# A vision tower on one core: the Mamba prologue spread over its neighbours, and the experts in plain fp32 on halves of the array

**Profile.** One profiled execution on the slowest core, in us unless ns is written; L12 is line 12 of the kernel. 1 busy time (PEld: TensorE's weight loads), 2 busy tenths in 40 slices (PEclk: granted clock), 3 DMA queues, 4 the chain that ended last, 5 costly groups with the idle time before them and its releaser, 6 DMA issues.

```text
span 588.3 us, 6107 instructions
## 1 busy us (share of the span) xinstructions
PE 450.5 (77%) x1768; PEld 246.9 (42%) x1768; DVE 442.4 (75%) x534; ACT 297.5 (51%) x414; POOL 268.4 (46%) x157
## 2 busy tenths in 40 slices
PE   3997983955978778878787499997766389999920
PEld 1443432312423323333332396684565356656620
DVE  5899996288999999999998552215466658767666
ACT  2776664375455555455553112113413179989821
POOL 2679765005688887688888200000020025545500
PEclk9999896665999999899999655568555589999965
DMA  7631123223200000000000300000000000000001
GB/s 260 218 73 47 45 81 90 85 84 89 81 18 0 0 1 0 0 0 1 1 0 1 73 0 1 1 1 0 1 0 2 0 0 2 0 0 0 0 1 36
DMA packets 26401, 19.03 MB, mean 32 GB/s; under 512 B 6343, under 2 KB 24072, under 8 KB 25992
## 3 DMA queue, kind: packets, MB, share of 16 engines
q1 hardware_dynamic: 26088, 18.19, 10.7%
q10 hardware_dynamic: 288, 0.52, 0.2%
HBM read 9.27 MB, written 0.52 MB: 17 GB/s over the span
## 4 chain that ended last, share of the span: by engine, by line
DVE 33%; issue 31%; PE 13%; POOL 12%; ACT 9%; DMA 1%; SPq 0%; POOLq 0%; DVEq 0%; ACTq 0%
DVE arena L1162 8%; DVE scanbufs L1162 8%; POOL hx L428 7%; DVE ps L1153 6%; ACT arena L552 5%; POOL arena L356 3%; PE ps L810 2%; PE ps L679 2%; PE ps L690 2%; PE ps L750 2%; PE ps L715 1%; DVE arena L1071 1%; PE ps L720 1%; PE ps L746 1%; DVE arena L1148 1%
## 5 line engine op out<-in xcount | busy, mean ns | idle before, releaser
L552 ACT ACTIVATE arena<-arena,Aneg 128x1008 f32<-128x1008 f32 x64 | 72.6, 1137 | 80.6 <-DVE scanbufs L1162 40.4
L403 POOL TENSOR_TENSOR arena<-scanbufs,arena 128x1024 f32<-128x1024 f32 x32 | 74.8, 2360 | 56.3 <-DVE arena L1162 39.2
L428 POOL TENSOR_TENSOR hx<-arena,hx 128x512 fp32r<-128x512 f32 x32 | 41.3, 1290 | 80.4 <-ACT hx L658 80.4
L1162 DVE TENSOR_TENSOR_SCAN arena<-arena,ps 128x1024 f32<-128x1024 f32 x32 | 71.4, 2275 | 0.6
L1162 DVE TENSOR_TENSOR_SCAN scanbufs<-arena,ps 128x1024 f32<-128x1024 f32 x32 | 71.4, 2273 | 0.6
L735 PE MATMUL ps<-arena,sel 96*128 96x512 bf16 x128 | 40.1, 397 | 40.2 <-DVE arena L1162 16.0
L750 PE MATMUL ps<-arena,ident 128*128 128x512 f32 x128 | 61.4, 601 | 0.2 <-POOL arena L403 0.2
L1299 DVE TENSOR_TENSOR arena<-arena,ps 128x512 f32<-128x512 f32 x64 | 43.9, 687 | 19.5 <-ACT arena L647 13.1
L941 PE MATMUL ps<-xs,w1s 128*128 x128 | 53.0, 502 | 2.2 <-DVE arena L1290 2.2
L356 POOL TENSOR_TENSOR arena<-arena 128x512 f32<-128x512 f32 x32 | 41.8, 1309 | 22.8 <-ACT arena L463 22.6
L403 POOL TENSOR_TENSOR h<-scanbufs 128x1024 f32<-128x1024 f32 x16 | 37.7, 2355 | 19.2 <-issue 18.2
(11 more groups left out here) (210 smaller groups left out, 819.8 us busy)
## 6 DMA issues: line engine op xcount, KB each, us to landing
wsel<-arena SPq DMA_DIRECT2D x64, 128.0 KB, 2.2
arena<-in_WrT SPq DMA_DIRECT2D x1, 2048.0 KB, 10.2
scanbufs<-in_points SPq DMA_DIRECT2D x6, 256.0 KB, 4.9
w<-in_w SPq DMA_DIRECT2D x3, 512.0 KB, 5.0
arena<-in_compact SPq DMA_DIRECT2D x4, 256.0 KB, 4.0
arena<-in_x SPq DMA_DIRECT2D x1, 1024.0 KB, 5.0
scanbufs<-in_points ACTq DMA_DIRECT2D x2, 256.0 KB, 3.7
scanbufs<-centered SPq DMA_DIRECT2D x16, 32.0 KB, 1.9
```

The costliest lines, as they stand in the source:

```text
L403: pool.tensor_tensor(hC[d][k % 2], Ccopy[k % 2], hs[d][k % 2], ALU.mult)\
L428: pool.tensor_tensor(hx[:, n % 4, 1], hg[:, n % 4], hx[:, n % 4, 0].bitcast(F32), ALU.subtract)\
L552: act.activation(dA[d].rearrange("p (b l) -> p b l", l=L)[:, :, lo:lo + L - 1], dl[:, :, lo:lo + L - 1], ACT.Exp, scale=Aneg[:, d, n:n + 1 ...
L1162: dve.tensor_tensor_scan(o, a, x, 0.0, ALU.mult, ALU.add).then_inc(sem(f"scanned{d}"), 1)
```

**Timings so far.**

| | us |
|---|---|
| median of 3 runs | 588.81 |
| the profiled execution's own time | 590.37 |
| its span in the trace | 588.3 |
| busy: TensorE, VectorE, ScalarE, GpSimd | 450.5, 442.4, 297.5, 268.4 |
| VectorE's 64 scans (L1162) | 142.8 |
| the 64 ScalarE decays (L552) | 72.6 |
| span of the stage from 480 to 500 us: TensorE, ScalarE busy of 20.00 | 20.00, 19.46 |
| TensorE's granted clock at 100 to 140 us, share of full speed | 0.59 |
| the same at 480 to 500 us | 1.00 |

**Task.**

```python
h = tok(x)                      # (32,64,64): obstacle costs + logsumexp over 32 components, per point
h = layernorm(h + mamba(h))
h = layernorm(h + routed_ffn(h))
h = layernorm(h + attention(h))
h = layernorm(h + moe(h))

# mamba, D_INNER = 128, D_STATE = 16, DT_RANK = 16
x, z = split(h @ W_in.T)        # 64 -> 2 x 128
x = silu(x)
dt_r, Bm, Cm = split(x @ W_xproj.T)          # 128 -> 16 + 16 + 16
dt = softplus(dt_r @ W_dt.T + b_dt)          # 16 -> 128
# forward and backward scans over the 64 positions, for each of 16 states:
#   s = exp(dt * A_n) * s + dt * x * Bm_n ;  y += s * Cm_n
y = concat(y_f * silu(z), y_b * silu(z))
# gate from the mean of y, then y @ W_out.T

# moe, 16 experts, 2 of them per token, weights by softmax of the top two logits
hid = relu(x @ w1[e] + b1[e])                # 64 -> 128
out = sum_e gate[e] * (hid @ w2[e] + b2[e])  # 128 -> 64
y = layernorm(x + out) * gamma + beta
```

**Patch.** The prologue is done in two halves of 1024 tokens. The first half's steps stand between the token stage's blocks 17 to 31, on all engines; from block 16 on, the blocks use three pairs of PSUM banks instead of four, and the fourth pair is the prologue's. The second half's steps stand in the first six scan steps. W_dt and the rank rows of W_xproj are multiplied on chip into one 128 x 128 matrix, so that the step sizes come straight from x; B and C are computed three times over, on 96 lanes, so that each plane is split in its own lanes. The eight Mamba loads are issued earlier, between the first squares and x, and the copy that spreads the selecting matrix moves from the end of the token stage to its start. In the expert stage w1, w2, the tokens and the hidden values stay plain fp32: the split, its copies and GpSimd's part are gone. Even experts use rows 0 to 63 of the array in the first product and columns 0 to 63 in the second, odd experts the other halves, and the gates are spread from two halves of rows. VectorE and ScalarE run 64 unrolled steps in place of two turns of a loop of 32.

```diff
-MOE_LOADS = 11
+MOE_LOADS = 12
+MAMBA_LOADS = 8
...
-        w1s = sb("w1s", [P, 2, E, HID], F32R)
-        xs = sb("xs", [P, TOK], F32R)
-        w2s = sb("w2s", [HID, E, 2 * D], F32R)
-        hx = sb("hx", [HID, 4, 2, BANK], F32R)
-        sb("place2", [P, NL * GROUPS * HID - 2 * E * HID - TOK - 2 * E * D - 8 * BANK])
+        xs = sb("xs", [P, TOK])
...
+            load(sel32[:], "sel32", "mamba_loaded")
+            load(WinT[:], "WinT", "mamba_loaded")
+            load(WxT[:], "WxT", "mamba_loaded")
+            load(Wxd[:], "Wxd", "mamba_loaded")
+            load(WdtT[:], "WdtT", "mamba_loaded")
+            load(bdt[:], "bdt", "mamba_loaded")
+            load(Aneg[:], "Alog", "mamba_loaded")
+            load(Dcol[:], "Dcol", "mamba_loaded")
...
+            pool.wait_ge(sem("mamba_loaded"), MAMBA_LOADS * 16)
+            pool.tensor_copy(sel[:], sel32[:].unsqueeze(2).broadcast_to([96, 32, P])).then_inc(sem("sel_ready"), 1)
...
-            pool.wait_ge(sem("w2_high"), 1)
-            pool.tensor_tensor(w2s[:, :, D:2 * D], w2[:], w2s[:, :, 0:D].bitcast(F32), ALU.subtract)\
-                .then_inc(sem("w2_low"), 1)
-            with pool.Fori(0, CHUNKS // 2) as c2:
-                for n in range(1, 2 * E, 2):
-                    pool.wait_ge(sem("hx_high"), c2 * (2 * E) + (n + 1))
-                    pool.tensor_tensor(hx[:, n % 4, 1], hg[:, n % 4], hx[:, n % 4, 0].bitcast(F32), ALU.subtract)\
-                        .then_inc(sem("low_odd"), 1)
+            pool.wait_ge(sem("moe_loaded"), MOE_LOADS * 16)
+            pool.tensor_copy(gate_sel, gate_rows[:].unsqueeze(2).broadcast_to([P, E // 2, P]))\
+                .then_inc(sem("gate_sel_ready"), 1)
...
+            def softplus_take(half, n):
+
+                act.wait_ge(sem("dt_done"), half + 1)
+                if n == 0:
+                    act.activation(half_of(delta, half), x_banks(half), ACT.Abs, bias=bdt[:, 0:1])\
+                       .then_inc(sem("dt_abs"), 1)
+                else:
+                    act.activation(half_of(du, half), x_banks(half), ACT.Relu, bias=bdt[:, 0:1])\
+                       .then_inc(sem("dt_relu"), 1)
...
+                if k == 20:
+                    act.wait_ge(sem("Wd_done"), 1)
+                    act.activation(WdT[:], ps[:, 7, 0:DI], ACT.Copy).then_inc(sem("Wd_ready"), 1)
+                if k == 19:
+                    log_sums(0)
                 if k == 22:
-                    log_sums(0)
+                    take_turned(0)
+                if k == 24:
+                    act.preload_act_table_set("silu_and_others")
+                    silu_x(0)
+                    act.preload_act_table_set("natural_log_exp_and_others")
+                if k == 26:
+                    keep_z0()
+                if k == 27:
+                    plane(0, 0)
+                if k == 29:
+                    plane(0, 1)
+                if k == 31:
+                    softplus_take(0, 0)
+            softplus_take(0, 1)
+            softplus_exp(0)
+            plane(0, 2)
             log_sums(1)
-            act.wait_ge(sem("V_turned"), 1)
-            act.activation(VT[0], banks(4, 6, D), ACT.Copy).then_inc(sem("VT_a"), 1)
...
-            act.preload_act_table_set("natural_log_exp_and_others")
...
+            softplus_ln(0)
...
+                if k == 0:
+                    take_turned(1)
...
+                if k == 0:
+                    act.preload_act_table_set("silu_and_others")
+                    silu_x(1)
+                    silu_z1()
+                    silu_z0()
+                    act.preload_act_table_set("natural_log_exp_and_others")
+                if k == 1:
+                    act.wait_ge(sem("z0_ready"), 1)
+                    softplus_take(1, 0)
+                    softplus_take(1, 1)
+                    plane(1, 0)
+                if k == 2:
+                    softplus_exp(1)
+                if k == 3:
+                    plane(1, 1)
+                    softplus_ln(1)
+                if k == 5:
+                    plane(1, 2)
...
-                    act.wait_ge(sem("moe_loaded"), MOE_LOADS * 16)
-                    act.wait_ge(sem("ffn_mm"), FFN_STEPS * 2)
-                    act.activation(w1s[:, 0], w1[:], ACT.Copy).then_inc(sem("w1_high"), 1)
-                    act.activation(w2s[:, :, 0:D], w2[:], ACT.Copy).then_inc(sem("w2_high"), 1)
...
-                    act.activation(hx[:, n % 4, 0], hg[:, n % 4, :], ACT.Copy).then_inc(sem("hx_high"), 1)
...
+            for n in range(CHUNKS * E):
+                e = n % E
+                act.wait_ge(sem("z_done"), n + 1)
+                if n >= 4:
+
+                    act.wait_ge(sem("hg_ready"), n - 3)
+                act.activation(hr[:, n % 4, :], ps[:, n % 4, :], ACT.Relu, bias=b1[:, e:e + 1])\
+                   .then_inc(sem("hr_ready"), 1)
+                if n >= E and e == 5:
+                    take_y(n // E - 1)
+            take_y(CHUNKS - 1)
...
+                if k == 21:
+                    turn_V(0)
+                if k == 22:
+                    pe.wait_ge(sem("Wd_ready"), 1)
+                    project(x_banks(0), 0, 0, "x_projected")
+                if k == 25:
+                    pe.wait_ge(sem("u_ready"), 1)
+                    project(z_banks(0), 0, 1, "z_projected")
+                if k == 26:
+                    pe.wait_ge(sem("z0_kept"), 1)
+                    project_u(dbl_banks(0), 0, WxT[:], "dbl_done")
+                if k == 29:
+                    pe.wait_ge(sem("plane0_ready"), 1)
+                    pe.wait_ge(sem("rest1_ready"), 1)
+                    pe.wait_ge(sem("Wd_ready"), 1)
+                    project_u(x_banks(0), 0, WdT[:], "dt_done")
...
+            next_B(0)
+            next_C(0)
+            turn_V(1)
+            next_B(1)
+            pe.wait_ge(sem("dt_abs"), 1)
+            pe.wait_ge(sem("dt_relu"), 1)
+            project(x_banks(1), 1, 0, "x_projected")
+            project(z_banks(1), 1, 1, "z_projected")
+            project_u(x_banks(1), 1, WdT[:], "dt_done")
+            pe.wait_ge(sem("z1_ready"), 1)
+            project_u(dbl_banks(1), 1, WxT[:], "dbl_done")
+            next_C(1)
+            next_B(2)
+            next_C(2)
+            next_B(3)
...
-                    for part in range(2):
-                        mm = pe.matmul(ps[:, e % 4, :], w1s[:, part, e, :], xs[:, bass.ds(at, BANK)],
-                                       start=(part == 0), stop=(part == 1))
-                    mm.then_inc(sem("z_done"), 1)
...
-                    for part in range(2):
-                        mm = pe.matmul(ps[:, 6 + n // E, :], w2s[:, e, :], hx[:, e % 4, part, :], start=False,
-                                       stop=(e == E - 1 and part == 1))
-                    mm.then_inc(sem("second_done"), 1)
...
+            def first(n):
+                r = slice(D * (n % 2), D * (n % 2) + D)
+                if n >= 4:
+                    pe.wait_ge(sem("hr_ready"), n - 3)
+                pe.matmul(ps[:, n % 4, :], w1[r, n % E, :], xs[r, n // E * BANK:(n // E + 1) * BANK],
+                          start=True, stop=True).then_inc(sem("z_done"), 1)
+
+            def gate(n):
+                if n >= 2:
+                    pe.wait_ge(sem("hg_ready"), n - 1)
+                r = slice(64 * (n % 2), 64 * (n % 2) + 64)
+                pe.matmul(ps[:, 4 + n % 2, :], gate_sel[r, n % E // 2, :], gate_planes[r, n // E * BANK:(n // E + 1) * BANK],
+                          start=True, stop=True).then_inc(sem("gate_spread"), 1)
+
+            def second(n):
+                e, c = n % E, n // E
+                if e == 0:
+                    if c >= 2:
+                        pe.wait_ge(sem("y_taken"), c - 1)
+                    pe.matmul(ps[:, 6 + c % 2, :], b2[:], gates3T[:, c * BANK:(c + 1) * BANK], start=True, stop=False,
+                              skip_group_check=True)
+                pe.wait_ge(sem("hg_ready"), n + 1)
+                pe.matmul(ps[D * (e % 2):D * (e % 2) + D, 6 + c % 2, :], w2[:, e, :], hg[:, n % 4, :], start=False,
+                          stop=(e >= E - 2), skip_group_check=True).then_inc(sem("second_done"), 1)
+
+            for n in range(4):
+                first(n)
+            for n in range(2):
+                gate(n)
+            for m in range(0, CHUNKS * E, 2):
+                for n in range(m + 2, min(m + 4, CHUNKS * E)):
                     gate(n)
-                    first(n + 1)
-                for n in range(2 * E):
-                    if n + 3 < 2 * E:
-                        gate(n + 3)
-                    if n + 4 < 2 * E:
-                        first(n + 4)
+                for n in range(m + 4, min(m + 6, CHUNKS * E)):
+                    first(n)
+                for n in range(m, m + 2):
                     second(n)
...
+            def plane_rest(half, n):
+
+                s, cols = slice(0, 96 - 32 * n), HALF_TOKENS[half]
```

(155 more changed lines are left out.)

248 lines of the change are left out of this document (66 added, 182 removed).

**Outcome.** The edit saved 1.8% of the run time.

The changed kernel takes 578.61 us, the median of 4 runs (577.60 to 579.18), beside 588.88 us before: a ratio of 0.9822 (95% interval 0.9804 to 0.9840). It is 10.3 us faster, and the forecast was 561 us.

The account below looks back on a forecast made before the run. The prediction took waits between engines to bound the gap before the scan, VectorE the scan and TensorE the experts. It summed 588.8 - 18 (prologue) - 7 (experts) - 3 (attention) = 561 us, range 547 to 575.

Parts of the forecast that it names:

- the prologue's move: Between token stage and scan: the scan starts 28 us earlier and gives some back, net gain 18 us.
- the experts: Expert stage: a pair of experts takes about 2.1 us, 1.05 a step where it was 1.16; 64 steps gain 7 us.
- the attention: Attention: VectorE's subtraction loses its slowdown beside GpSimd's split of w2, ScalarE's weight copies go; gain 3 us.
- The token stage: Token stage: half of ScalarE's ten added operations and some 6 us of TensorE show; last exponential at 97 us.
- The tail before the scan: After the last exponential: softplus, combination and step sizes take 8 us more; scan starts near 106 us.
- The scan: Scan: gives some gain back, 5 us for VectorE's operations and another 5 us for table loads and activations.
- The second term: Scan: table loads and activations of the second half stand before the next decays, 5 us.
- The first term: Scan: VectorE bounds it and gets four operations of about 1.2 us, 5 us.
- The forecast's way to lose: Experts' second product: column halves don't run together, 27 us over 32 pairs; prologue gain also lost, about 599 us; slower: 0.05.

**Why the prediction was wrong.**

The direction was right, the size was not: 10.3 us were gained where 28 were forecast, 578.6 us in place of 561. The forecast gave the prologue's move 18 us, the experts 7 and the attention 3. The main cause of the miss is that the moved prologue cost nearly as much where it was put as it had cost where it stood. The gap between the token stage and the scan shrank from 43.4 to 9.0 us, 34.4 us, but the token stage became 13.4 us longer and the scan 15.4 us; 5.5 us remained in the traces. In the medians the move was worth 2.3 us: with the old prologue and the new experts the kernel took 580.9 us. With the second half's work left out of the scan the kernel took 564.5 us and the scan 181.5 us, as before the change (181.4), so the 15.3 us of the scan come with that work.

**The token stage.** The forecast let about half of ScalarE's added operations show beside some 6 us of TensorE, and put the last exponential at 97 us, 6.7 us later than before; it started at 103.7, 13.4 us later. This is the first step that failed: it treated the engines' shares as if they hid each other. In the trace of before, the exponentials of the last six of the 32 blocks are 2.0 us apart in the mean, and from 78.9 to 86.4 us the chain of waits is TensorE alone, with one likelihood and one take of maxima in turn, so TensorE had no room there:

```profile
80.03 1.06 PE ps L679 x4
81.09 1.06 PE ps L690 x4
```

The chain after the change shows the prologue's five groups of products on it with their full 7.0 us, and when two of them were done twice, 3.43 us more of TensorE, the exponentials around them moved apart by 3.43 us. ScalarE's pair of table loads came on top: without it the blocks around it were 2.0 us closer. A plane remainder on VectorE adds 1.2 us. And VectorE's combination of the first half, which the forecast put at nothing, took 2.7 us more: the change moved it from block 25 to block 20, where its two operations ran beside two of GpSimd and took 4.53 us; before, they took 1.78 us. Block 19's exponential was only 0.5 us later than before. These five come to 13.4 us, what was measured, though only two of the projections and the table loads were tried by themselves. The loss of a pair of PSUM banks was tried alone in the kernel before: 589.4 us beside 589.1, nothing.

**The tail before the scan.** Forecast at 8 us beyond the last exponential; it is 9.0. Right.

**The scan.** The forecast took 10 us: 5 for four operations on VectorE, 5 for table loads and activations before the decays. The second term had the right size, partly by luck: the wait for the decay is 4.89 us, but a slow TensorE is in it. Its projections to x and z took 3.79 us there, at a granted clock of 0.50, and the first table load ended 1.84 us before the product that ScalarE needed, so it cost nothing. In the kernel without table loads the wait was 1.29 us; of the 3.6 us less, 2.2 are TensorE's, whose projections took 1.99 us at a clock of 1.00, and 1.4 the second load's. The first term was too small. With VectorE's four operations left out the kernel took 570.6 us, 8.0 us less, and the steps that held them 7.5 us less. The forecast priced each at 1.2 us, but the last took 3.26 us for the same shape that takes 1.23 us just ahead of the scan, while this ran on GpSimd, itself longer than its usual 2.36 us (GpSimd's timeline of the changed kernel):

```profile
159.48 3.33 POOL L427 TENSOR_TENSOR centered<-scanbufs 128x1024 f32<-128x1024 f32 x1
```

The Trainium skill, in "SBUF — State Buffer" (Terms), has VectorE and GpSimd arbitrate for one pair of ports, held for a whole instruction, so that the loser stops. The trace agrees, with 3.26 us in place of 1.23.

The third part was not in the forecast at all: a wait of 4.1 us for TensorE in the fourth step. TensorE's program has the second half's products and the first accumulations, at a granted clock of 0.64 to 0.75 in the mean between 113 and 142 us, ahead of the rows that the scan needs next; the first two products of these accumulations took 3.75 us, the next two of the same kind 1.88. The wait went away with the second half's work and stayed, at 4.9 us, when only VectorE's part was left out, and with it TensorE's wait for VectorE's plane remainder. Whether the order or the clock makes it was not tried.

**The experts.** Forecast 7 us, and 3 for the attention. With the new experts alone the kernel took 580.9 us, 7.9 us less: 2.9 in the attention, as forecast, and 5.0 in the experts. For a pair of experts the forecast took two pairs of products of 1.13 us and a gate product, less an overlap that no row showed, as 2.1 us; it takes 2.19 us. And a part is lost at the start: in that kernel's trace TensorE issues four first products before the first gate product, at a granted clock of 0.59 in the mean, so VectorE's first product comes 3.8 us after the first product, where it came 1.7 us after it before. The forecast's way to lose, column halves that run one after the other, did not happen: two fp32 products on column halves took 1.08 us together. (With the prologue's gain lost too, its parts add up to 606 us, 561 + 27 + 18, and not to 599.) The Trainium skill, in "TensorEngine Tiling (Array Packing)" (Theoretical Speedup), gives up to twice the rate for a dimension of 64 or less; beside 1.98 us for two products on the same rows before the change the trace agrees.

**The table loads.** The Trainium skill, in "ScalarE: Activation LUTs" (What ACT_TABLE_LOAD costs), gives about 1.28 us for the load and 1.38 us for a drain, 2.66 us a switch. The trace has the load at 1.28 us with the next activation 0.01 us behind it. Leaving out the token stage's two won 2.0 us there, 1.0 us a load; of the scan's two, one lay in a wait for TensorE and the other was worth 1.4 us. The measurement decides: nearly the load alone, and a drain doesn't show.

**What to carry to other kernels.**

Before a serial stretch is spread into its neighbours, find the engine that sets the neighbour's pace, and add that engine's share of the moved work at full price; what hides is only the rest. Here the neighbours had 2.1 us of TensorE in each block of about 2.1 us at the end of the token stage and 5.6 us of VectorE in each 5.6 us scan step, and the 34 us taken from the gap made them 29 us longer. A two-input VectorE operation moved to where GpSimd is busy should be priced from a row that stands beside GpSimd, not from a quiet one. And before a difference between two traces is put down to an edit, TensorE's granted clock in that stretch should be compared: of 3.6 us that seemed to be table loads, 2.2 went with the clock.

**What was not expected of the hardware.**

In one kernel the granted clock was another in a stage that neither the change nor that kernel's edit touches. The routed layers, from the gating of y to their norm, with the same 472 TensorE records, in the changed kernel (columns: the stretch, its length, busy us and records of TensorE, weight loads, VectorE, ScalarE and GpSimd, then granted clock, DMA share, GB/s):

```profile
329.81:398.29 68.48, 62.31 (x472) 49.96 (x472) 23.57 (x42) 12.84 (x21) 2.53 (x2) 0.58 0.00 1
```

and in the kernel without table loads:

```profile
323.41:381.06 57.65, 51.48 (x472) 42.14 (x472) 23.60 (x42) 12.42 (x21) 2.54 (x2) 0.71 0.00 1
```

The mean granted clock was 0.58 and 0.71 of full speed, and the stretch 68.5 and 57.7 us long; before the change it took 69.0 us at 0.58, and in the traces of the five other kernels 68.6 to 69.1 us at 0.58. The difference is 10.8 us, as much as the whole change is worth. That trace is the one of the 558.8 us run; the same kernel's other runs, up to 577.0 us, have none, so it is not shown that this stage spread them. Whether the values in the kernel without table loads, which differ since a copy stands for the silu, have a part in it was not tried.
